# A gated cross-attention block: context columns of two key tiles multiplied ahead of the latents' columns, one context load on another queue, and the last down products in another order

**Profiler page.** One profiled execution on the slowest core, in us unless ns is written; L12 is line 12 of the kernel. 1 busy time (PEld: TensorE's weight loads), 2 busy tenths in 40 slices (PEclk: granted clock), 3 DMA queues, 4 the chain that ended last, 5 costly groups with the idle time before them and its releaser, 6 DMA issues.

```text
span 173.9 us, 3530 instructions; the slowest of 8 cores (172.8 to 173.9 us)
## 1 busy us (share of the span) xinstructions
PE 165.8 (95%) x1312; PEld 141.0 (81%) x1312; DVE 107.1 (62%) x260; ACT 108.7 (62%) x237; POOL 72.4 (42%) x90
## 2 busy tenths in 40 slices
PE   6599999999999999999999899999999999999983
PEld 6468879967777777788767679869999999999982
DVE  2499663532766554355484584536899898985552
ACT  3183998355987697876465574555866867734340
POOL 2077857802798869999263333148000000000000
PEclk9999999999999999999999999999999999999999
DMA  3899260068004910000000000089999000000001
GB/s 67 256 312 303 41 229 0 0 189 326 0 0 127 339 48 0 4 0 0 0 4 0 4 2 0 0 270 291 294 314 357 10 4 0 0 4 0 4 0 53
DMA packets 3969, 16.74 MB, mean 96 GB/s; under 512 B 582, under 2 KB 1390, under 8 KB 3184
## 3 DMA queue, kind: packets, MB, share of 16 engines
q1 hardware_dynamic: 3942, 16.50, 30.1%
q10 hardware_dynamic: 10, 0.02, 0.1%
HBM read 16.29 MB, written 0.23 MB: 95 GB/s over the span
## 4 chain that ended last, share of the span: by engine, by line
PE 90%; DMA 3%; ACT 2%; DVE 2%; issue 1%; SPq 0%
PE bank L424 18%; PE bank L425 17%; PE bank L426 17%; PE bank L560 8%; PE bank L603 8%; PE bank L577 8%; PE bank L476 4%; PE bank L485 4%; PE bank L468 4%; DMA ctx_raw<-in_ctx 3%; PE bank L439 1%; PE bank L768 1%; PE bank L766 1%; SPq L376 0%; PE bank L718 0%
## 5 line engine op out<-in xcount | busy, mean ns | idle before, releaser
L1122 DVE TENSOR_REDUCE nmax<-bank 112x1 f32<-112x487 f32 x32 | 19.8, 660 | 20.0 <-PE bank L560 19.9
L1443 POOL TENSOR_SCALAR prob<-prob,rinv 112x487 f32<-112x487 f32 x32 | 21.7, 694 | 23.7 <-DVE rinv L1129 23.7
L857 ACT ACTIVATE prob<-bank,nmax 112x487 f32<-112x487 f32 x32 | 21.1, 664 | 12.3 <-DVE nmax L1122 12.3
L425 PE MATMUL bank<-xnT_h,w_l 128*128 128x224 f32 (+1 forms) x94 | 25.7, 274 | 0.0
L426 PE MATMUL bank<-xnT_l,w_h 128*128 128x224 f32 (+1 forms) x94 | 25.7, 273 | 0.0
L424 PE MATMUL bank<-xnT_h,w_h 128*128 128x224 f32 (+1 forms) x94 | 25.7, 273 | 0.0
L1478 POOL TENSOR_TENSOR w_l<-raw,w_h 128x360 fp32r<-128x360 f32 x24 | 22.4, 966 | 5.3 <-ACT w_h L885 5.3
L1002 ACT ACTIVATE sl<-bank 128x224 f32<-128x224 f32 (+1 forms) x26 | 9.3, 356 | 17.3 <-PE bank L426 17.1
L426 PEld LDWEIGHTS bank<-xnT_l,w_h 128*128 128x128 f32 (+1 forms) x94 | 17.9, 190 | 0.0
L424 PEld LDWEIGHTS bank<-xnT_h,w_h 128*128 128x128 f32 (+1 forms) x94 | 17.8, 189 | 0.0
L425 PEld LDWEIGHTS bank<-xnT_h,w_l 128*128 128x128 f32 (+1 forms) x94 | 17.8, 189 | 0.0
(11 more groups left out here) (150 smaller groups left out, 411.8 us busy)
## 6 DMA issues: line engine op xcount, KB each, us to landing
raw<-in_experts SPq DMA_DIRECT2D x5, 1392.0 KB, 8.8
raw<-in_experts SPq DMA_DIRECT2D x5, 768.0 KB, 10.8
wq<-in_wq SPq DMA_DIRECT2D x1, 1024.0 KB, 10.6
raw<-in_wv SPq DMA_DIRECT2D x2, 512.0 KB, 11.4
raw<-in_wo SPq DMA_DIRECT2D x2, 512.0 KB, 6.1
raw<-in_wk SPq DMA_DIRECT2D x3, 256.0 KB, 5.7
ctx_raw<-in_ctx SPq DMA_DIRECT2D x3, 120.0 KB, 2.3
ctx_raw<-in_ctx SPq DMA_DIRECT2D x1, 360.0 KB
```

The lines of the kernel that those rows point to most:

```text
L425: pe.matmul(out_ap, s_lo, m_hi, start=False, stop=False)
L857: act.activation(prob[:, n % 4, 0:SK], score_banks(b, j)[u][0:L, 0:SK], ACT.Exp, bias=nmax[:, n:n + 1], accum_out=rsum[:, n:n + 1]).then_i ...
L1122: dve.tensor_reduce(nmax[:, n:n + 1], score_banks(b, j)[u][0:L, 0:SK], AX.X, ALU.max, negate=True).then_inc(maxed, 1)
L1443: pool.tensor_scalar(prob[:, n % 4, 0:SK], prob[:, n % 4, 0:SK], rinv[:, n:n + 1], 1.0, ALU.mult, ALU.mult).then_inc(normed, 1)
```

**Timings so far.**

- Time, median of 3 runs: 175.05 us (175.05 to 175.17)
- The profiled execution, its own time: 175.71 us
- Its span on the slowest core (6): 173.9 us
- Spans of cores 0 to 7: 173.5, 173.2, 173.3, 173.4, 172.9, 173.1, 173.9, 172.8 us
- Busy, PE / DVE / ACT / POOL: 165.8 / 107.1 / 108.7 / 72.4 us
- Granted TensorE clock: 1.000 (0.998 to 1.000 by core)

**Reference program.**

```python
def _L0_xattn_ref(x, latents, Wq, Wkv, Wo, ln1_w, ln1_b, ln2_w, ln2_b):
    xn = _layernorm(x, ln1_w, ln1_b)              # context rows
    ln = _layernorm(latents, ln2_w, ln2_b)        # latent rows
    q = ln @ Wq
    kv = jnp.concatenate([xn, ln], axis=-2) @ Wkv
    k, v = jnp.split(kv, 2, axis=-1)
    q, k, v = (heads(q), heads(k), heads(v))      # 16 heads of 64
    logits = jnp.einsum('bhld,bhsd->bhls', q * scale, k * scale)
    w = jax.nn.softmax(logits, axis=-1)
    out = jnp.einsum('bhls,bhsd->bhld', w, v)
    return out.transpose(0, 2, 1, 3).reshape(B, L, INNER) @ Wo

def _L0_ffn_ref(x, gate_w, eg, eu, ed, sg, su, sd):
    scores = softmax(xf @ gate_w.T)               # 4 experts, the best 2 kept
    topk_w, topk_idx = jax.lax.top_k(scores, 2)
    comb = ...                                    # their shares, normalised
    y_exp = (silu(xf @ eg.T) * (xf @ eu.T)) @ ed.T, for each expert
    y = sum(comb * y_exp) + silu(xf @ sg.T) * (xf @ su.T) @ sd.T

x = x + tanh(g_xattn[0]) * _L0_xattn_ref(ctx_1024, _layernorm(x), ...)
x = x + tanh(g_ffn[0]) * _L0_ffn_ref(_layernorm(x), ...)
```

**Modification.** There are three parts.

1. The load of the third context set of batch 0 is issued by ScalarE's queue, behind the load of the odd rows, and no longer as the third on SyncE's queue.
2. The context columns of `kv_h` (374 of 375) get semaphores of their own. TensorE multiplies them for key tiles 0 and 1 before it transposes the latents, and multiplies the remaining columns afterwards; tiles 2 and 3 follow as before. VectorE takes the latents' statistics behind the three context normalisations, and its context columns ahead of the latents' normalisation. ScalarE takes the first key weights and its context columns ahead of the square root for the latents.
3. `LAST_DOWN` has pieces 2 and 3 of batch 1 ahead of piece 4 of batch 0.

One of the 13 warming products goes, too.

```diff
--- before.py
+++ after.py
@@ -31,7 +31,8 @@
 CT = 3
 PAIRS = 8
 TOKENS = 4
-WARM = (13, 3)
+WARM = (12, 3)
+AHEAD_TILES = 2
 
 
 LINE = 64
@@ -252,6 +253,7 @@
         kproj, k_hi_done, k_lo_done, vproj, v_out = map(sem, (
             "kproj", "k_hi_done", "k_lo_done", "vproj", "v_out"))
         qproj, q_hi_done, q_lo_done = map(sem, ("qproj", "q_hi_done", "q_lo_done"))
+        kv_ctx_act, kv_ctx_dve = map(sem, ("kv_ctx_act", "kv_ctx_dve"))
         scored, maxed, exped, inverted, normed, turned = map(sem, (
             "scored", "maxed", "exped", "inverted", "normed", "turned"))
         turned_out = [sem(f"turned_out{u}") for u in range(2)]
@@ -297,7 +299,7 @@
 
             return PIECES * (e - LATER) + i + 1
 
-        LAST_DOWN = [(2, 0), (3, 0), (4, 0), (2, 1), (3, 1), (5, 0), (4, 1), (5, 1)]
+        LAST_DOWN = [(2, 0), (3, 0), (2, 1), (3, 1), (4, 0), (5, 0), (4, 1), (5, 1)]
 
         def outputs_done(e, b):
 
@@ -372,7 +374,7 @@
                 sp.dma_start(wk_raw(part), Wk[part - 1].rearrange("p (c n) -> p c n", c=C)
                              ).then_inc(wk_in[part], 16)
 
-            for r in range(CT):
+            for r in range(CT - 1):
                 sp.dma_start(ctx_raw[0:SR - ODD, 0, r, :],
                              ctx_in[0, 0:CT * (SR - ODD), :].rearrange("(p r) d -> p r d", r=CT)
                              [:, r, :]).then_inc(ctx_row[r], 16)
@@ -425,9 +427,9 @@
                 pe.matmul(out_ap, s_lo, m_hi, start=False, stop=False)
                 return pe.matmul(out_ap, s_hi, m_lo, start=False, stop=stop)
 
-            def turn_rows(b):
-
-                for r in range(CT + 1):
+            def turn_rows(b, tiles=range(CT + 1)):
+
+                for r in tiles:
                     n = SR if r < CT else L
                     if r < CT:
                         pe.wait_ge(context_done, CT * b + r + 1)
@@ -467,6 +469,28 @@
                 for c in range(C):
                     pe.matmul(k_bank(b, j)[:, 0:KW], wkv_h[:, 0, c, j * P:(j + 1) * P],
                               kv_h[:, c, b, :], start=(c == 0), stop=False)
+
+            EVEN = S - S % 2
+
+            def keys_with_context(j):
+
+                if j == 0:
+                    pe.wait_ge(kv_ctx_act, 1)
+                    pe.wait_ge(kv_ctx_dve, 1)
+                if j % 2 == 0:
+                    pe.wait_ge(wk_hi, j // 2 + 1)
+                for c in range(C):
+                    pe.matmul(k_bank(0, j)[:, 0:EVEN], wkv_h[:, 0, c, j * P:(j + 1) * P],
+                              kv_h[:, c, 0, 0:EVEN], start=(c == 0), stop=False)
+
+            def keys_with_latents(j):
+
+                if j == 0:
+                    pe.wait_ge(kv_hi_act, 1)
+                    pe.wait_ge(kv_hi_dve, 1)
+                for c in range(C):
+                    pe.matmul(k_bank(0, j)[:, EVEN:KW], wkv_h[:, 0, c, j * P:(j + 1) * P],
+                              kv_h[:, c, 0, EVEN:KW], start=False, stop=False)
 
             def keys_with_rests(b, j):
 
@@ -633,10 +657,15 @@
 
             pe.wait_ge(const_set, 8)
             keep_clock(WARM[0])
-            turn_rows(0)
+            turn_rows(0, range(CT))
             keep_clock(WARM[1])
 
-            for j in range(HP):
+            for j in range(AHEAD_TILES):
+                keys_with_context(j)
+            turn_rows(0, [CT])
+            for j in range(AHEAD_TILES):
+                keys_with_latents(j)
+            for j in range(AHEAD_TILES, HP):
                 keys_with_hi(0, j)
             for j in range(HP):
                 keys_with_rests(0, j)
@@ -816,15 +845,21 @@
                     act.wait_ge(kvt_done, C * B)
                 weights_in(wq_h[:, :, cols], wq[:, :, cols], wq_in, wq_hi)
 
-            def values_in(dst, b):
+            def context_in(dst, b):
 
                 act.wait_ge(ctx_turned if b == 0 else kvt_done, C * b + 1)
-                act.activation(dst[:, 0, b, 0:S], turned_context(b, 0), ACT.Identity,
-                               bias=lnw[:, 1, 0:1], scale=lnw[:, 0, 0:1])
+                return act.activation(dst[:, 0, b, 0:S], turned_context(b, 0), ACT.Identity,
+                                      bias=lnw[:, 1, 0:1], scale=lnw[:, 0, 0:1])
+
+            def latents_in(dst, b):
                 if b == 0:
                     act.wait_ge(kvt_done, 1)
                 return act.activation(dst[:, 0, b, S:SK], turned_latents(b, 0), ACT.Identity,
                                       bias=lnw[:, 3, 0:1], scale=lnw[:, 2, 0:1])
+
+            def values_in(dst, b):
+                context_in(dst, b)
+                return latents_in(dst, b)
 
             def keys_hi(b, j):
                 act.wait_ge(kproj, PAIRS * b + j + 1)
@@ -877,6 +912,9 @@
 
             act.dma_start(ctx_raw[SR - ODD:SR, 0, :, :], ctx_in[0, CT * (SR - ODD):CT * SR, :]
                           .rearrange("(p r) d -> p r d", r=CT)).then_inc(ctx_loaded[0], 16)
+            act.dma_start(ctx_raw[0:SR - ODD, 0, CT - 1, :],
+                          ctx_in[0, 0:CT * (SR - ODD), :].rearrange("(p r) d -> p r d", r=CT)
+                          [:, CT - 1, :]).then_inc(ctx_row[CT - 1], 16)
             act.wait_ge(const_set, 8)
             def early_expert_hi(e, i):
                 if i == 0:
@@ -899,11 +937,12 @@
             act.wait_ge(c_aggr, CT)
             act.activation(ve[:, 0, 0:CT], mv[:, 0, 0:CT, 1], ACT.Sqrt, bias=eps[0:SR, 0:1]
                            ).then_inc(c_root, 1)
+            key_weights_hi(0)
+            context_in(kv_h, 0).then_inc(kv_ctx_act, 1)
             act.wait_ge(x_aggr, 1)
             act.activation(ve[0:L, 0, CT:CT + 1], mv[0:L, 0, CT, 1:2], ACT.Sqrt,
                            bias=eps[0:L, 1:2], scale=1 + EPS).then_inc(x_root, 1)
-            key_weights_hi(0)
-            values_in(kv_h, 0).then_inc(kv_hi_act, 1)
+            latents_in(kv_h, 0).then_inc(kv_hi_act, 1)
             key_weights_hi(1)
             values_in(val, 0).then_inc(val_act, 1)
             key_weights_hi(2)
@@ -1072,17 +1111,23 @@
                                   rstd[:, b, r:r + 1], ALU.subtract, ALU.mult
                                   ).then_inc(context_done, 1)
 
-            def values_in(dst, b):
+            def context_in(dst, b):
 
                 dve.wait_ge(ctx_turned if b == 0 else kvt_done, C * (b + 1))
                 if b == 0:
                     dve.wait_ge(wk_in[0], 16)
-                dve.tensor_scalar(dst[:, 1, b, 0:S], turned_context(b, 1), lnw[:, 0, 1:2],
-                                  lnw[:, 1, 1:2], ALU.mult, ALU.add)
+                return dve.tensor_scalar(dst[:, 1, b, 0:S], turned_context(b, 1), lnw[:, 0, 1:2],
+                                         lnw[:, 1, 1:2], ALU.mult, ALU.add)
+
+            def latents_in(dst, b):
                 if b == 0:
                     dve.wait_ge(kvt_done, C)
                 return dve.tensor_scalar(dst[:, 1, b, S:SK], turned_latents(b, 1), lnw[:, 2, 1:2],
                                          lnw[:, 3, 1:2], ALU.mult, ALU.add)
+
+            def values_in(dst, b):
+                context_in(dst, b)
+                return latents_in(dst, b)
 
             def values_hi(b, c):
                 dve.wait_ge([val_act, val_dve][c], b + 1)
@@ -1183,16 +1228,15 @@
                 if r > 0:
                     context_var(0, r - 1)
             context_var(0, CT - 1)
-            latent_stats(0)
             first_context_rstd()
             for r in range(CT):
                 context_norm(0, r)
-                if r == 0:
-                    latent_var(0)
+            latent_stats(0)
+            latent_var(0)
+            context_in(kv_h, 0).then_inc(kv_ctx_dve, 1)
             first_latent_rstd()
             latent_norm(0)
-
-            values_in(kv_h, 0).then_inc(kv_hi_dve, 1)
+            latents_in(kv_h, 0).then_inc(kv_hi_dve, 1)
             values_in(val, 0).then_inc(val_dve, 1)
             values_lo(0, 1)
             for r in range(CT):
```

**Forecast.** It took TensorE's unbroken stretch, from 11.88 us on core 6 until just before the end, as the bound. The slowest core gains some 0.5 us, plus 0.1 for possibly earlier weights: 174.4 us, range 173.7 to 175.3.

**Effect.** Change in run time: +1.2%.

The changed kernel takes 177.1 us (176.71 to 177.99) against 175.05 us. The ratio is 1.0121, with a 95% interval of 1.0104 to 1.0138: 1.2% slower. The profiled execution took 176.71 us. One of the changed kernel's six runs took 198.36 us with two cores of one die at a mean clock near 0.83, a slower state that also struck some runs of other kernels here, and all figures leave such runs out.

What follows compares the result with a forecast made beforehand.

Steps and rivals of the forecast that it cites:

- The end: Last down products: six products moved ahead of piece 4 fill TensorE's hole of 0.69 us, taking 0.7 us off.
- The loads: Kernel start: the third context row on the other queue lets the first key weights land 0.4 to 0.7 us earlier.
- The size of the detour: Kernel start: latents' root behind ScalarE's first work, with the transposes, exposes 1.3 us between weights landing and tile 2.
- From cores to the time: Whole kernel: core 0 from 173.5 to about 173.4 us, core 6 from 173.9 to about 172.9; slowest gains some 0.5.
- The strongest way to the other side: Start: weights land no earlier, whole 1.3 us exposed on a core; after the end's 0.7, 175.5 us; chance of slower 0.18.

**Why the prediction was wrong.**

The prediction was 174.4 us, between 173.7 and 175.3, and faster; the kernel took 177.1 us. The main cause of the loss is the new order of the key tiles at the start. It costs twice. It makes TensorE start key tile 2 about 1.35 us later behind ScalarE's context columns (3.88 to 3.94 us after their start, where it was 2.54 to 2.56). And in each of the changed kernel's five runs some core lost half its clock, for about 3.4 us in the profile, which cost core 7 there 1.57 us; with idle products in TensorE's waits no core lost it. With the new order alone the kernel took 177.49 us against 174.84; with the other two parts and the old order it took 174.38 us against 175.2.

The account, in medians: 175.2, less 0.64 for the last products, less 0.18 for the other queue, gives 174.38. The changed kernel is 2.7 us above that: 1.1 to 1.3 by schedule (175.8 with the waits filled, less 0.3 for the filling, less 174.38; and 176.15 less 174.84 in the one run of the new order alone that kept every clock) and the rest, about 1.5, by the clock. The medians come from three series of runs, in which the kernel before took 175.05, 175.2 and 174.84 us, so a tenth or two is not settled.

- **The end.** It said that products put ahead of a late operand fill a hole of 0.69 us and give 0.7 us. Right: the order of the last products alone gives 0.64 us, and the chain has no wait there any more.
- **The loads.** It said that the third context row on the other queue lets the first weights land 0.4 to 0.7 us earlier. In the profile after they land between 7.0 and 8.3 us, on core 0 at 7.04 and not at 8.46; but core 0 before was a late draw. Four profiled executions with the old queue start the conversion of these weights at 7.63 us in the mean of their cores, four with the new queue at 7.58, so the estimate of 0.4 to 0.7 us is not borne out. What does come earlier is the context: the root of its statistics starts at 6.28 us in the mean with the old queue and at 5.57 with the new. In the time this part was worth about 0.2 us, inside the intervals of the runs that show it.
- **The size of the detour.** It said 1.3 us between the landing of the first weights and tile 2. Measured on core 0: 4.42 us against 3.07, so 1.35. The size was right and the reason half of it. It blamed the latents' square root, which stands behind ScalarE's first work; that path is there (the latents' rows are ready 0.06 us before their transposes start on core 7), but with the root put first the distance was still 4.33 us. A second path of the same length runs beside it: in TensorE's order the four context products (0.95 us) and then the transposes (0.21 us) now stand between the context columns and the latents' columns. That the size came out is in part luck. It did say that computing tiles 0 and 1 early saves nothing, since TensorE idles ahead of tile 2 anyway. It did not ask what that early work delays.
- **From cores to the time.** It moved core 0 by +0.6 us at the start and core 6 by -0.3, took 0.7 off both at the end, and let the later of the two stand for the slowest of eight. This step failed, by taking up to 0.7 us of earlier weights off the detour of 1.3. The two cores themselves came in at or under the forecast (172.8 and 172.8 us against 173.4 and 172.9); it was others that were last. Core 6 was slowest before because its row landed last in that one execution. On cores 4 and 7, where both loads had been early, tile 2 moved from 10.88 to 11.99 and from 10.93 to 12.12 us. On core 2, where the weights landed at about 8.3 us both times, it moved from 11.33 to 12.71 us, and its span was 174.0 us at full clock. Since any core can have the late load, the price to set was the full 1.3 us less what the earlier loads give (0.2 us).
- **The clock.** It had no term for it, and this is the larger miss. It treated idle time of TensorE as free. The granted clock was 1.00 between 8 and 12 us on every core before, behind 13 and 3 products that compute nothing. After, TensorE was busy 1.87 us between 8 and 12 us on core 7 (3.63 before), and from about 12.6 to 16 us the granted clock was 0.50, which is 1.2 GHz and not 2.4. With nine idle products in the new waits no core of ten runs lost its clock, and the time fell from 177.1 to 175.8 us although the filling itself costs about 0.3. With three idle products taken out of the kernel before, and nothing else, three runs of ten had a core at 0.99 and took 176.3 to 176.8 us in place of 175.2, which fits but is a small count.
- **The strongest way to the other side.** It gave 175.5 us, with the whole detour on a core and the end's gain taken off. For the schedule by itself that is near what was found: an estimate of 174.38 and 1.1 to 1.3, so 175.5 to 175.7. The range left it out, and the clock came on top.

The Trainium skill, in "TensorE: Matmul & The Clock Gate", Part 1, "The HAM clock gate", states that TensorE has two clock levels, 1.2 GHz when it has been idle and 2.4 GHz when it has been busy, and that the point at which it changes moves from run to run. The trace of the changed kernel agrees with the two levels (0.50 and 1.00), and shows a moving point from core to core of one execution: the granted clock falls to 0.50 at about 11.5 us on core 5, 12.4 on core 1 and 12.6 on core 7. How it moves between runs no trace here shows, as each kernel was profiled once.

What stays open is which cores lose the clock. Busy time between 8 and 12 us does not order them by itself: core 1 lost it with 2.62 us, core 0 kept it with 2.42. Nor does the sum of TensorE's waits in the first 14 us (without the first, for the constants): core 6 before kept its clock with 2.3 us, core 1 after lost it with 2.0. The three that lost it in the profile after had ended their first warming products at 6.0 to 6.5 us, the other five at 6.6 to 7.1, and with the root put first the two that lost it ended them at 6.0 and 6.2, the other six at 6.9 to 7.1. But with the new order alone (and 13 such products) three cores ended them at 6.1 to 6.3 and kept the clock, so an early end is not enough, and no run tried whether it matters.

Three ways to save the new order were not tried: idle products ahead of the wait for the context columns, its latents' transposes in another place, and ScalarE's order. In the changed kernel ScalarE idles 1.05 us on cores 0 and 7 before the latents' columns until they are transposed, and behind that wait stand the second weights' conversion (0.52 us) and the context columns of `val` (0.56 us), which need nothing of the latents. Ahead of the wait they would fill it, and by the durations of core 0 the conversion would again lie 3.1 us or so before tile 2, as before the change (an estimate; TensorE's waits for the latents' columns of tiles 0 and 1 would then be longer).

**What to carry to other kernels.**

Before you reorder the start of a kernel, add up TensorE's waits until the first unbroken stretch on every core, old and new; if their mean grows (here from 1.2 to 1.8 us), the clock is at stake, and a lost clock (1.57 us here) can cost more than the waits do. Work of an in-order engine that is moved ahead of a wait delays everything written behind it: it pays only if nothing behind it was about to be ready, so follow the chain through the engine's own order as well as through the one that feeds it. When loads land at varying times on eight cores, price a change on the core with the worst mix of landings, and time the independent parts one by one; here two parts of three were sound (174.38 us together) and the third hid them.

**What the runs showed of the hardware.**

- No single wait of TensorE between warming and the end of tile 3 was over 1.1 us on core 7 after (1.1, 0.6 and 0.7), and the granted clock still fell to 0.50, from about 12.6 us, when TensorE was already back in unbroken work, until about 16 us. On core 5 it fell at about 11.5 us, within the wait ahead of tile 2, and was back at 1.00 by 15 us.
- It fell on 16 of 40 cores of the changed kernel, 9 of 40 with the new order alone, 15 of 32 with the latents' root put first in the new order, 3 of 80 with three idle products fewer in the old order, and on none of 80 with idle products in the waits. The sum of TensorE's waits in the first 14 us, as a mean over the cores of each profiled execution, orders these: 2.2 us for 15 of 32, 1.8 for 16 of 40, 1.7 for 9 of 40, 1.4 for 3 of 80, 0.6 for none of 80; the kernel before, with none of 136, had 1.2. The slowest of eight cores sets the time: with 9 of 40 cores struck, four runs of five took the longer time.
- A core's mean clock of 0.990 over the whole span looks like nothing; it is a stretch of some 3.4 us at half clock, on each of the three cores of the profiled run (0.57 mean over 4 us on core 7). In five cores of the unprofiled runs the mean was 0.977 to 0.981 and the span 176.0 to 177.0 us, about twice that loss; no trace shows where.
